# Masking two tiles at once, and moving a weight fold out of the stage that uses it

## What was changed

Graph attention: the mask works in place on two tiles in one instruction, in a ring of eight tiles of 2048 words that takes the place of two relu and two masked buffers. The values move to another region so that the ring finds room. ScalarE waits for TensorE to free a slot of the ring and no longer for the mask.

```diff
-    cb = core.take(2 * N, m.ring).rearrange("p (u n) -> p u n", u=2)
-    Wt = core.take(2 * N).rearrange("p (u n) -> p u n", u=2)
-    Pt = core.take(2 * N).rearrange("p (u n) -> p u n", u=2)
+    cb = core.take(2 * N, m.big_c).rearrange("p (u n) -> p u n", u=2)
+    SLOTS = 8
+    Wt = core.take(SLOTS * N).rearrange("p (s n) -> p s n", s=SLOTS)
...
-                def relu(jt, v):
-                    act.wait_ge(prob_done, h * T + (jt + 1))
+                def relu(jt):
+                    act.wait_ge(mm_done, h * T + (jt + 1))
                     g = G[:, jt, bass.ds(h, 1)]
...
-                for jt in range(4):
-                    relu(jt, jt % 2)
+                for jt in range(SLOTS - 2):
+                    relu(jt)
                 if before:
                     move_sums(h - 1, 1 - par)
...
-                def prob(jt, v):
-                    dve.wait_ge(relu_done, h * T + (jt + 1 + 2 * T))
-                    dve.wait_ge(mm_done, h * T + (jt + 1))
-                    nc.vector.scalar_tensor_tensor(Pt[:, v], Wt[:, v], 1.0, m.adj[:, jt], ALU.add, ALU.mult) \
+                def prob(jt):
+                    pair = Wt[:, jt % SLOTS:jt % SLOTS + 2, :]
+                    dve.wait_ge(relu_done, h * T + (jt + 2 + 2 * T))
+                    nc.vector.scalar_tensor_tensor(pair, pair, 1.0, m.adj[:, jt:jt + 2, :], ALU.add, ALU.mult) \
                         .then_inc(prob_done, 1)
...
-                def products(jt, v):
-                    pe.wait_ge(prob_done, h * T + (jt + 3))
+                def products(jt):
+                    if jt % 2 == 0:
+                        pe.wait_ge(prob_done, h * (T // 2) + (jt // 2 + 1))
```

```diff
+            for dst, src in ((Wq, qk[0]), (Wk, qk[1]), (bq[:, :], qk_biases[0]), (bk[:, :], qk_biases[1])):
+                sp.dma_start(dst, src).then_inc(fold_in, 16)
+            for k in range(KD + 1):
+                sp.wait_ge(fold_moved, k + 1)
+                sp.dma_start(fold_dram[k, :, :], xas[:, k % 2]).then_inc(fold_stored[k % 2], 16)
             load_u(0)
...
+                if g == 2 * T:
+                    sp.wait_ge(r_done, 2 * T)
+                    sp.dma_start(Wv[:, :, :], wv_dram).then_inc(next_in, 16)
+                    sp.dma_start(M[:, :, :], fold_dram[0:KD, :, :].rearrange("k p d -> p k d")).then_inc(next_in, 16)
...
                 if i + 3 < T:
                     logits(g + 3)
+                if g == 0:
+                    fold(2)
+                    fold(3)
+                    fold_biases()
...
             for g in range(3):
                 logits(g)
+            fold(0)
+            fold(1)
             for g in range(END):
                 round_of(g)
...
+            def move_fold(k):
+                act.wait_ge(fold_done, k + 1)
+                if k >= 2:
+                    act.wait_ge(fold_stored[k % 2], 16 * (k // 2))
+                nc.scalar.activation(xas[:, k % 2], core.bank(4 + k % 2), ACT.Copy, scale=SCALE if k < KD else 1.0) \
+                    .then_inc(fold_moved, 1)
...
                         sums(*passes[n])
                     if n == 0 and i == 0:
                         exps(g + 2)
+                    if g == 0 and 2 <= n <= KD + 2:
+                        move_fold(n - 2)
```

```diff
+    CHUNKS = [slice(0, 1), slice(1, TC)] + [slice(c * TC, (c + 1) * TC) for c in range(1, QUARTERS)]
+    QUERY = TC + 1
...
+            for t in range(T + 2):                  # VectorE
+                if t < T:
+                    statistics(t)
+                if 0 <= t - 1 < T:
+                    output(t - 1)
+                if t < T:
+                    scale(t)
+                if 0 <= t - 1 < T:
+                    scale_of_output(t - 1)
+                if 0 <= t - 2 < T:
+                    move(t - 2)
...
             for t in range(T):                      # TensorE
                 turn(t)
                 if t:
                     project(t - 1)
-                if t and t % TC == 0:
-                    queries(t // TC - 1)
+                if t >= QUERY:
+                    queries(t - QUERY)
             project(T - 1)
-            queries(QUARTERS - 1)
+            for n in range(T - QUERY, T):
+                queries(n)
```

More of the change, by code:

```diff
@@ L566, in head @@
                 for jt in range(T):
-                    products(jt, jt % 2)
+                    products(jt)
                     if before and jt == 3:
@@ L862, in nucleus_steps @@
     last_xaT = core.take(D).rearrange("p (k n) -> p k n", k=KD)
+    bq, bk, tb = (core.take(KD) for _ in range(3))
+    base = core.take(1)
+    Wq, Wk = U[:, 0], U[:, 1]
+    SCALE = 1.0 / float(D) ** 0.5
+    Wv, M = (core.take(KD * D, n * KD * D).rearrange("p (k d) -> p k d", k=KD) for n in (2, 3))
+    fold_in, scaled, fold_done, fold_moved, next_in = (sem(n) for n in (
+        "fold_loaded", "scaled", "folded", "fold_moved", "next_weights_loaded"))
+    fold_stored = [sem(f"fold_stored{u}") for u in range(2)]
     l_done, nmax_ready, e_ready, mid_ready, acc_ready = (sem(n) for n in ("logits", "minus_max", "exp", "mid", "s_sums"))
@@ L1013, in r_product, with fold, fold_biases @@
                     done.then_inc(r_done, 1)
+            def fold(k):
+                if k == 0:
+                    pe.wait_ge(fold_in, 64)
+                if k >= 2:
+                    pe.wait_ge(fold_moved, k - 1)
+                accumulate(nc, core.bank(4 + k % 2), [(Wq[:, o, k * P:(k + 1) * P], Wk[:, o]) for o in range(KD)]) \
+                    .then_inc(fold_done, 1)
+            def fold_biases():
+                pe.wait_ge(scaled, 2)
+                pe.wait_ge(fold_moved, KD)
+                accumulate(nc, core.bank(4), [(bk[:, o:o + 1].broadcast_to([P, P]), Wq[:, o]) for o in range(KD)])
+                for k in range(KD):
+                    accumulate(nc, core.bank(5)[:, k:k + 1], [(Wk[:, o, k * P:(k + 1) * P], bq[:, o:o + 1])
+                                                              for o in range(KD)])
+                accumulate(nc, core.bank(5)[:, KD:KD + 1], [(bq[:, o:o + 1].broadcast_to([P, P]), bk[:, o:o + 1])
+                                                           for o in range(KD)]).then_inc(fold_done, 1)
             def turn(g, groups):
                 pe.wait_ge(a_ready, g + 1)
+                if g == 0:
+                    pe.wait_ge(fold_moved, KD + 3)
                 if Begun.halves:
@@ L1276, in first_round @@
                     sum_y(END)
+                if g == 0 and k == 6:
+                    dve.wait_ge(fold_in, 64)
+                    nc.vector.tensor_scalar(bk[:, :], bk[:, :], SCALE, None, ALU.mult).then_inc(scaled, 1)
+                    nc.vector.tensor_scalar(bq[:, :], bq[:, :], 1.0, None, ALU.mult).then_inc(scaled, 1)
             def later_round(g, k):
@@ L1351, in move_xa @@
                 act.wait_ge(rs_ready, g + 1)
+                if g < 2:
+                    act.wait_ge(fold_stored[g], 16 * len(range(g, KD + 1, 2)))
                 if g >= 2:
@@ L1429, in _, with nucleus_out_and_dot_front @@
             post(T + END)
-def nucleus_out_and_dot_front(core, m, y_dram, x_dram, gamma_dram, beta_dram, weights, biases):
+    return Wv, M, tb, base
+def nucleus_out_and_dot_front(core, m, folded, y_dram, x_dram, gamma_dram, beta_dram, wrow_dram, bv_dram):
     nc = core.nc
     sem = lambda n: core.sem(f"df_{n}")
-    Wq, Wk, Wv, M = (core.take(KD * D, n * KD * D).rearrange("p (k d) -> p k d", k=KD) for n in range(4))
+    Wv, M, tb, base = folded
     hT = core.take(T * D, T * D).rearrange("p (k n) -> p k n", k=KD)
@@ L1447, in nucleus_out_and_dot_front @@
     bv = core.take(D, m.free)
-    crow, base = core.take(T), core.take(1)
-    bq, bk, tb = (core.take(KD) for _ in range(3))
+    crow = core.take(T)
     rstd2, nmr2, var2, std2 = (core.take(T) for _ in range(4))
@@ L1452, in nucleus_out_and_dot_front @@
     st2 = core.take(6)
-    SCALE = 1.0 / float(D) ** 0.5
     TC = T // QUARTERS
-    w_in = [sem(f"weights_loaded{n}") for n in range(3)]
-    g_in = sem("norm_weights_loaded")
-    x_in, y_in = ([sem(f"{n}_loaded{c}") for c in range(QUARTERS)] for n in "xy")
+    CHUNKS = [slice(0, 1), slice(1, TC)] + [slice(c * TC, (c + 1) * TC) for c in range(1, QUARTERS)]
+    chunk_of = lambda t: 0 if t == 0 else 1 if t < TC else t // TC + 1
+    g_in, w_in = sem("norm_weights_loaded"), sem("biases_loaded")
+    x_in, y_in = ([sem(f"{n}_loaded{c}") for c in range(len(CHUNKS))] for n in "xy")
     own_done, var_ready, root_done, nmr_ready, n1_ready, biased, out_ready = (sem(n) for n in (
         "v_chain", "variance", "root", "minus_mean", "normal", "biased", "out_ready"))
[L1460 to L1464, removed]
+    var2_ready, root2_done, nmr2_ready = (sem(n) for n in ("out_variance", "out_root", "out_minus_mean"))
+    h_ready, turned, ht_ready, v_done, v_moved, t_done, t_moved, c_ready = (sem(n) for n in (
+        "h_ready", "turned", "hT", "values", "values_moved", "queries", "queries_moved", "constants"))
```

(118 more changed lines are left out.)

125 lines of the change are left out of this document (37 added, 88 removed).

## The program it belongs to

```python
# layer 0 (16 heads of 32) and layer 3 (8 heads of 64): additive attention over a 0/1 adjacency
e = leaky_relu(e_src[:, :, None] + e_dst[:, None, :], 0.2)      # heads x N x N
att = softmax(where(adj > 0, e, NEG)); h = att @ Wh
...
# layer 1: two nucleus steps; A = softmax over the logits that make up 0.9 of each row's mass
for s in range(2):
    A = nucleus(Xa @ W1 @ W2 @ (Xa @ W3).T)
    Xf = R @ Xf; Xa = A @ Xa; Z = Z + Xf @ U1s[s] + Xa @ U2s[s]
out1 = layernorm(X + Z) * gamma + beta
...
# layer 2: dot attention over the adjacency
q = h @ W_q.T + b_q; k = h @ W_k.T + b_k; v = h @ W_v.T + b_v
z = (q @ k.T) / sqrt(D) * adj; z = where(z == 0, -10000, z)
out2 = relu(softmax(z) @ v)
```

## The kernel as it stood

| | |
|---|---|
| median of three runs | 3695.52 us |
| profiled execution | 3701.64 us, span 3699.9 us |
| TensorE (PE) busy | 3235.5 us, 87% |
| VectorE (DVE) busy | 2743.2 us, 74% |
| ScalarE (ACT) busy | 2207.7 us, 60% |
| mask of graph attention, line 463, 384 times | 890.1 us busy, 2346 ns each |
| relu of graph attention, line 349, 384 times | 769.6 us busy, 2006 ns each |

### Profiler output for the unedited kernel

One profiled execution on the slowest core, in us unless ns is written; L12 is line 12 of the kernel. 1 busy time (PEld: TensorE's weight loads), 2 busy tenths in 40 slices (PEclk: granted clock), 3 DMA queues, 4 the chain that ended last, 5 costly groups with the idle time before them and its releaser, 6 DMA issues. The chain is left out here.

```text
span 3699.9 us, 40024 instructions
## 1 busy us (share of the span) xinstructions
PE 3235.5 (87%) x15000; PEld 1369.0 (37%) x15000; DVE 2743.2 (74%) x3603; ACT 2207.7 (60%) x2151; POOL 241.6 (7%) x184
## 2 busy tenths in 40 slices
PE   7788888887599999896899999959999997899978
PEld 3212121153244444442344444424444443322226
DVE  4799999966999999959999999553233334388864
ACT  2688888725888888717898998122111111377743
POOL 1011111012000000000000000020000000011100
PEclk9999999987799999997999999979999999999989
DMA  6100000021111121113011111130111113200011
GB/s 154 36 35 23 23 34 23 12 99 39 20 26 29 29 32 31 32 40 126 25 50 35 34 35 34 34 137 0 49 43 43 43 43 89 52 24 23 23 63 45
DMA packets 118915, 163.17 MB, mean 44 GB/s; under 512 B 38568, under 2 KB 72232, under 8 KB 113640
## 3 DMA queue, kind: packets, MB, share of 16 engines
q1 hardware_dynamic: 81152, 136.29, 10.8%
q0 software_dynamic: 37632, 25.17, 4.7%
HBM read 157.05 MB, written 29.56 MB: 50 GB/s over the span
## 5 line engine op out<-in xcount | busy, mean ns | idle before, releaser
L204 PE MATMUL banks<-arena 128*128 128x512 f32 (+5 forms) x3024 | 944.8, 465 | 77.9 <-DMA arena<-L_Wk 23.0
L1330 ACT ACTIVATE arena<-arena 128x2048 uint8<-128x2048 f32 x480 | 955.6, 1998 | 44.5 <-DVE arena L1210 36.5
L463 DVE SCALAR_TENSOR_TENSOR arena<-arena 128x2048 f32<-128x2048 f32 x384 | 890.1, 2346 | 77.7 <-PE banks L555 48.0
L555 PE MATMUL banks<-arena 128*32 128x512 f32 x7168 | 831.8, 599 | 111.9 <-DVE arena L463 111.8
L349 ACT ACTIVATE arena<-arena 128x2048 f32<-128x2048 f32 x384 | 769.6, 2006 | 189.5 <-DVE arena L463 175.4
L204 PEld LDWEIGHTS banks<-arena 128*128 128x128 f32 (+3 forms) x3024 | 453.2, 174 | 526.0 <-issue 431.6
L1192 DVE SCALAR_TENSOR_TENSOR arena<-arena 128x2048 bf16<-128x2048 f32 x272 | 639.3, 2350 | 1.1
L1039 PE MATMUL banks<-arena 128*128 128x512 f32 x1024 | 474.9, 624 | 59.5 <-ACT arena L1345 59.5
L555 PEld LDWEIGHTS banks<-arena 128*32 128x32 f32 x7168 | 196.0, 109 | 706.7 <-DVE arena L463 381.3
L1010 PE MATMUL banks<-arena 128*128 128x512 bf16 (+1 forms) x1280 | 420.3, 480 | 0.0
L1039 PEld LDWEIGHTS banks<-arena 128*128 128x128 f32 x1024 | 202.8, 200 | 327.0 <-issue 248.7
(11 more groups left out here) (169 smaller groups left out, 2317.1 us busy)
## 6 DMA issues: line engine op xcount, KB each, us to landing
arena<-adjT POOLq DMA_DIRECT2D x48, 512.0 KB, 14.0
arena<-c SPq DMA_DIRECT2D x24, 1024.0 KB, 4.7
arena<-adjT SPq DMA_DIRECT2D x16, 1024.0 KB, 6.2
arena<-adj SPq DMA_DIRECT2D x16, 1024.0 KB, 5.0
arena<-x SPq DMA_DIRECT2D x12, 1024.0 KB, 13.5
x<-arena SPq DMA_DIRECT2D x32, 256.0 KB, 2.0
y<-arena SPq DMA_DIRECT2D x32, 256.0 KB, 2.4
arena<-L_U SPq DMA_DIRECT2D x4, 1024.0 KB, 8.5
```

The source lines that it names most:

```text
L204: last = nc.tensor.matmul(out, lhsT, rhs, start=(n == 0), stop=(n == len(pairs) - 1))
L463: nc.vector.scalar_tensor_tensor(Pt[:, v], Wt[:, v], 1.0, m.adj[:, jt], ALU.add, ALU.mult) \
L555: last = nc.tensor.matmul(sums(par, b)[i * Q:(i + 1) * Q, :], Vs[:, par, jt, b * Q:(b + 1) * Q], Pt[:, v, i * BANK:(i + 1) * BANK], start= ...
L1330: nc.scalar.activation(out[g % 2][:, :], Es[u][:, :], func, bias=tables[u][:, MINUS, h:h + 1], accum_out=total[u]).then_inc(acc_ready, 1)
```

## Timing with the edit

Faster: a run takes 1.0% less time than it did.

The changed kernel takes 3660.46 us (median of four runs, 3658.6 to 3661.08) against 3697.4 us for the kernel before beside it: ratio 0.9899, 95% interval 0.9881 to 0.9916, or 37 us less. That is 1%, and clear of noise. Its profiled execution took 3661.08 us, with a span of 3659.3 us.

What follows compares the result with a forecast made beforehand. VectorE was taken to bound the first graph attention, TensorE the last. First graph attention -30, stage ahead of dot attention -28 and the fold in nucleus step 1 +8 sum to -50 us, so 3645 us, range 3622 to 3668.

Steps and rivals of the forecast that it cites:

- the one that the forecast put first: First graph attention, where VectorE sets the pace: 2.1 us less per head, 34 us over sixteen heads, less 4 us.
- the stage ahead of dot attention: Without the fold and with a first load of one tile, going tile by tile, this stage gains 28 us.
- the fold: 24 us of TensorE work ahead of dot attention, moved to nucleus step 1; charged 8 us there for ScalarE and VectorE waits.
- a pair at 4.35 us: First graph attention: estimated time of a two-tile mask issued back to back; a 2048-element mask takes 2.29 us.
- one delay of 0.9 us a head: First graph attention: one GpSimd delay, counted with eight pairs and the finish in a head of 36.6 us.
- the 4 us that it took off for the first and last pair: First graph attention: 4 us for the longer first and last pair, taken off the 34 us over sixteen heads.
- the last graph attention: TensorE is saturated there (288 matmuls in 31.34 us), so pairs give nothing.
- the first turn: Stage ahead of dot attention: first turn expected near 2442 in the trace, where it started at 2469.12 before.
- the next stage's first matmul: After the stage ahead of dot attention: it came at 2606.03; the stage was expected to end near 2577.
- five tiles at 6 us, eleven at 7.3, five query products at 3.43: Stage ahead of dot attention: first five tiles held by VectorE, then TensorE at 7.3 us a tile, five query products left last.

## Review

### Why the prediction was right, and where its sum was off

**Direction and range.** 3645 us was forecast, 3622 to 3668 as the range, and the kernel takes 3660.46: faster, as forecast, by 37 us instead of 50. The main cause is the one that the forecast put first: VectorE's masks set the pace of the first graph attention, whose heads went from 38.73 to 37.00 us; that stage, from its first mask on, went from 624.6 to 598.7 us. With the new graph attention alone in the old kernel the time is 3671.68 us, ratio 0.9926. The second cause is the stage ahead of dot attention, 203.7 to 176.7 us. Nucleus step 1 gave 12.5 us back. In the two profiled executions the gain is 40.6 us; the 9 us that are missing from the forecast's 50 are 6.3 us in the first graph attention (23.7 us with the later first mask, 30 forecast), 4.5 us of the fold and smaller sums of both signs.

**What made the heads shorter was named wrongly.** The forecast took a pair at 4.35 us against two masks with their waits, and credited the pair. The pair's size was right (4.34 us from one to the next), though the forecast's own terms, twice 2.13 us of work and 0.16 us fixed, add up to 4.42 us, which is how long a pair lasts; how it came to 4.35 is not on record. What it compared with was wrong: a single mask lasts 2.29 us, but one that waits for nothing starts 2.20 us after the one before it. A kernel with the same ring of eight slots and one tile in each mask took 3649.52 us, 11 us less than with pairs; its first graph attention took 593.6 us and not 598.7, and its heads 36.67 us. The ring ends VectorE's waits for ScalarE: with two buffers a mask started 0.12 us after the end of its relu, and masks came every 2.275 us; with eight slots the relus are some 8 to 12 us ahead, and masks come every 2.20 us. The pair itself saves only 2 x 2.202 - 4.335 = 0.07 us.

**The term that was mis-sized is the delay by GpSimd.** The forecast kept one delay of 0.9 us a head. In the kernel before two masks of a head already came late beside GpSimd's gathering of values, by 0.75 to 0.85 us and by 0.41 us; under pairs it is 0.88 and 0.42 us. So it is 1.2 to 1.3 us a head before and 1.3 us after, and the forecast counted the first of the two alone: 0.4 us a head, some 6 us over sixteen heads, about what the stage fell short by. (The head that it read was also one of the longer ones, for heads before took 38.75 and 38.45 us in turn, which is another 2 us; by difference, the 4 us that it took off for the first and last pair were 2 us too many.) Single masks in the ring lose only 0.43 us a head. With the gathering taken out of both kernels (all but the first two heads then work with old values) a head takes 35.69 us with pairs and 36.24 us with single masks: the order turns round, which shows that the collision with GpSimd, and not the coarser step, eats the pair's advantage in this stage. The loss does not go by the length of a mask, for the 2048 wide masks before lost nearly as much as the pairs. These numbers split the ring's gain as well: a head was 2.49 us longer before than with single masks that wait for nothing (38.73 against 36.24 us, in the head that was read), of which 1.26 us are the two late masks and the other 1.23 us, by difference, the waits for ScalarE. The Trainium skill, page "SBUF — State Buffer", section "Who interferes with whom", says that a VectorE instruction with two SBUF inputs contends with a GpSimd instruction that reads SBUF, for a pair of ports that one of them holds exclusively; the trace agrees in that masks and gathering both last longer where they meet.

**In the last graph attention the forecast said nothing would change, and 2.3 us were gained.** TensorE sets the pace there. A head went from 44.5 to 43.7 us, in part because a short wait of 0.32 us for a mask is gone; but with pairs the first product waits for two relus and a mask of two tiles: TensorE stands 10.84 us before it, 6.86 us before the change and 6.89 us with single masks in the ring. With single masks the stage takes 478.3 us, with pairs 482.4. The Trainium skill, page "Perfetto Trace Analysis", section "Optimizing Scalar/DVE Operations", advises larger operations where an engine is saturated and smaller ones where it only causes bubbles on others; the runs without the gathering agree: 35.69 us a head with pairs against 36.24 where VectorE is saturated, 482.5 us with pairs against 477.1 for the stage where it is not. With the gathering the first half does not hold: 37.00 us with pairs against 36.67.

**The stage ahead of dot attention was sized well, by errors that cancel.** 28 us were forecast, 27.0 measured. From the stage's start, which lies 13 us earlier in the trace after, the first turn was forecast at 25.7 us and came at 23.1; the next stage's first matmul was forecast at 160.7 us and came at 162.7, two tiles having waited 5.76 and 8.16 us after the first turn. The forecast's terms (five tiles at 6 us, eleven at 7.3, five query products at 3.43) add up to 127.5 us from the first turn, while its end stands 135 us behind it; the 7.5 us between have no term, and 139.6 us were measured. Ahead of the second of the two waits VectorE stood 5.42 us for a bias that is loaded last; that was not tried apart. A kernel without the fold there, but by quarters, needs 194.1 us for the stage: going tile by tile is worth 17.4 us, taking out the fold 9.6 us.

**The fold's price, 8 us, was 12.5 us, and 17.3 us against a kernel that enters nucleus step 1 at the same clock.** The forecast named the mechanism, ScalarE waiting in order inside its sums, and sized it too low: ScalarE stood 6.38 us for the bias products and 7.50 us for the R product, which TensorE did only after the fold. With the R product first, the second half of the fold and the bias products in TensorE's idle time after it, and the last moves later on ScalarE, the stretch from the first logits to the first row block's final selection fell from 87.6 to 73.3 us and the kernel to 3647.55 us, ratio 0.9858. So most of the price was the place in the two queues and not the work: of the 17.3 us, 3.8 stay. Which of the two queues saved more was not tried apart.

### What to carry to other kernels

Ask first whether a stage gains from deeper buffers or from wider instructions, and try them apart: here the ring with single masks was better than the ring with pairs, because pairs went on losing 1.3 us a head to GpSimd's work beside them, where single masks in the ring lost 0.4, and because pairs made their first consumer wait longer. Work that is moved into another engine's idle time has to go behind what in-order engines wait for next, and its results have to be fetched after they are sure to be there; the fold cost 17 us with 19 us of it ahead of a product that ScalarE needed, and about 4 us with that work behind it. No run had single masks and the late fold together. Taking work out of a stage pays only as far as that stage then has something else to do.

### What the runs showed of the hardware that was not expected

GpSimd's multiply and copy behave in opposite ways under VectorE's masks in the ring: with single masks the multiply, 1.07 us when alone, lasts 20.67 us, across nine masks, and the copy after it 0.63 us, and VectorE loses about 0.4 us a head (35.75 against 35.31 us without it); with pairs the multiply lasts 1.26 us and the copy 4.82 us, and VectorE loses 1.3 us (36.06 against 34.76 us). Neither is it the width of a mask: in the kernel before, with single masks and two buffers, the multiply lasted 1.08 to 3.20 us, the copy 2.69 us, and VectorE lost 1.2 to 1.3 us a head. Under single masks in the ring the multiply ends at 431.70 us, 0.93 us after the last mask of the row; alone it takes 1.07 us, so it seems to have run only when VectorE paused to finish a head. Why it gets through earlier with pairs was not settled.

The same eight logits matmuls took 7.16 us in one kernel and 3.67 us in another whose nucleus code is identical, after 2.32 and 0.78 us of idle time of TensorE. The granted clock was 0.50 in the first (1.2 GHz) and 1.00 in the second (2.4 GHz). Dot attention, which the change does not touch, shows the same on a smaller scale: 32 of its first matmuls took 15.70 us and not 14.00, at a granted clock of 0.89 and not 1.00, and the stage 1.7 us more. The time of a stage can move by 3.5 us with the clock at which TensorE enters it, so a stage is best compared with a kernel that enters it in the same way.
